# Attention stage: when q is loaded, where the softmax sums are inverted, and the order of small weight loads

**Profiler page.** How to read it: one execution, slowest core, us unless ns; L and a number is a source line. 1 busy time by engine, 2 the same in 40 slices (tenths; PEclk the granted TensorE clock), 3 DMA queues, 4 the chain that set the end, 5 groups by cost and what they waited for, 6 DMA issues and landing times. The chain is left out here.

```text
span 1280.8 us, 27534 instructions
## 1 busy us (share of the span) xinstructions
PE 1171.8 (91%) x7914; PEld 1006.3 (79%) x7914; DVE 834.3 (65%) x1831; ACT 813.4 (64%) x1823; POOL 665.8 (52%) x650
## 2 busy tenths in 40 slices
PE   2799997799999699989999999999997799879998
PEld 1467676688878699989999899989997677667773
DVE  6567886688716577767777777767776546254552
ACT  2267686688837588878888888878885522122210
POOL 0366689988701355645556455555566755053300
PEclk9899999999999899999999999999998999989999
DMA  9999667555566799899898989889996476676001
GB/s 348 412 403 360 234 188 223 186 180 178 161 176 168 241 297 302 277 311 289 278 314 266 306 294 310 289 290 311 314 290 229 146 277 216 198 248 196 1 1 66
DMA packets 223008, 312.93 MB, mean 244 GB/s; under 512 B 20420, under 2 KB 184516, under 8 KB 213828
## 3 DMA queue, kind: packets, MB, share of 16 engines
q1 hardware_dynamic: 201570, 244.00, 57.2%
q0 software_dynamic: 20480, 67.13, 15.6%
q10 hardware_dynamic: 866, 0.79, 0.2%
HBM read 265.57 MB, written 46.27 MB: 243 GB/s over the span
## 5 line engine op out<-in xcount | busy, mean ns | idle before, releaser
L615 POOL DMA_INDIRECT vt<-vcache,v_now x256 | 286.3, 1118 | 70.6 <-issue 57.2
L1057 PE MATMUL o_ps<-probs_t,vt 128*128 128x128 f32 x2048 | 274.3, 278 | 0.7 <-issue 0.7
L1357 DVE CUSTOM_DVE_ANT_0 probs<-s_ps,mask 128x544 f32<-128x544 f32 x256 | 184.0, 719 | 127.7 <-issue 126.8
L1057 PEld LDWEIGHTS o_ps<-probs_t,vt 128*128 128x128 f32 x2048 | 252.7, 194 | 1.7 <-issue 0.9
L870 ACT ACTIVATE probs_t<-pt_ps 128x512 f32<-128x512 f32 x256 | 151.7, 593 | 82.5 <-PE pt_ps L1035 79.1
L888 ACT ACTIVATE probs<-probs,low 128x544 f32<-128x544 f32 x256 | 190.0, 742 | 0.1
L1314 DVE TENSOR_TENSOR k_lo<-kt,k_hi 128x544 fp32r<-128x544 f32 x256 | 185.6, 725 | 4.7 <-ACT k_hi L827 4.7
L1035 PE MATMUL pt_ps<-const,probs 128*128 128x128 f32 x1024 | 156.5, 276 | 28.1 <-ACT probs L888 21.1
L1020 PE MATMUL s_ps<-k_hi,q_hi 128*128 128x288 f32 (+1 forms) x512 | 170.4, 333 | 2.3 <-DVE low L1357 2.3
L827 ACT ACTIVATE k_hi<-kt 128x544 fp32r<-128x544 f32 x256 | 167.0, 653 | 0.0
L957 PE MATMUL proj_ps<-w_hi,x1t_hi 128*128 128x512 f32 x384 | 158.1, 412 | 5.1 <-ACT square L858 2.6
(11 more groups left out here) (117 smaller groups left out, 2209.4 us busy)
## 6 DMA issues: line engine op xcount, KB each, us to landing
kt<-kcache SPq DMA_DIRECT2D x512, 128.0 KB
w_sb<-w SPq DMA_DIRECT2D x33, 1024.0 KB, 11.7
w_raw<-wqkv SPq DMA_DIRECT2D x22, 1024.0 KB, 6.1
qk_scratch<-staged SPq DMA_DIRECT2D x80, 256.0 KB, 3.4
q_raw<-qk_scratch SPq DMA_DIRECT2D x32, 512.0 KB, 7.4
o_scratch<-o_sb SPq DMA_DIRECT2D x31, 512.0 KB
inv_b<-inv_scratch SPq DMA_DIRECT2D x8, 1920.0 KB, 11.4
o_raw<-o_scratch SPq DMA_DIRECT2D x7, 2048.0 KB, 11.5
```

The source lines that it names most:

```text
L615: pool.indirect_dma_start(vt[:, k, j], None, vcache.rearrange("r (f n) -> (r f) n", f=HALVES), bass.IndirectOffsetOnAxis(ap=v_now[:, c, f ...
L1057: last = pe.matmul(o_ps[:, h, 0:P], vt[:, f, j, h * D:(h + 1) * D], probs_t[:, n % 2, j * P:(j + 1) * P], start=(j == 0), stop=False)
L1357: dve.tensor_tensor_reduce(probs[:, n % (2 * PER)], scores_ps, mask[:, n // HK % 2], -SCALE, 3e38, ALU.add, ALU.min, low[:, n % 4:n % 4 + 1])\
```

**Timings so far.**

- time, median of 3 runs: 1288.64 us
- profiled execution, its own time: 1282.67 us
- its span in the trace: 1280.8 us
- granted TensorE clock, mean: 0.981 of full speed
- TensorE busy: 1171.8 us, 91%
- VectorE busy: 834.3 us, 65%
- ScalarE busy: 813.4 us, 64%
- GpSimd busy: 665.8 us, 52%

**Computes.**

```python
q = _rope(_rmsnorm(q, q_norm_w), pos)
k = _rope(_rmsnorm(k, k_norm_w), pos)
kc = k_cache[block_table].reshape(bsz, L, HK, D)
vc = v_cache[block_table].reshape(bsz, L, HK, D)
k_all = jnp.concatenate([kc, k], axis=1)
v_all = jnp.concatenate([vc, v], axis=1)
scores = jnp.einsum('bqhd,bkhd->bhqk', q, k_all) * SCALE
scores = jnp.where(valid[:, None, None, :], scores, -1e+30)
probs = jax.nn.softmax(scores, axis=-1)
o = jnp.einsum('bhqk,bkhd->bqhd', probs, v_all)
x = x + jnp.einsum('bse,de->bsd', o.reshape(bsz, seqlen, HQ * D), Wo)
...
w = weights[subjects]                    # L2: one 32x32 matrix per sequence
x = x + jnp.einsum('bct,bcd->bdt', x, w)
```

**Patch.**

- q of a sequence is loaded one sequence earlier into the buffer that the q just split has left; its load now waits for that split, and stands at the same place in SyncE's program order, behind the new v.
- The sums of each of the first 30 sequences are inverted by VectorE one sequence at a time (128x8 each), and the inverses, no longer the sums, are transposed in the last loop body; VectorE then copies them where it inverted them.
- For the late pairs the reciprocal of a pair's sum comes ahead of the next pair's masked minimum on VectorE, no longer behind it; GpSimd's normalisation covers the 512 cached columns alone, and the 32 new columns are scaled where they are gathered.
- GpSimd divides one head (in two halves) between the late pairs, no longer four; the other three move behind the late pairs. The counts of s_onorm rise by one.
- The 32 small loads of L2's weights (L593) stand behind the last loads of Wo and o, no longer ahead of the third and fourth pair of groups.

The declarations (a tile inverse_q, two semaphores in the place of s_totals, a wider gap tile) are left out below.

```diff
@@ -496,6 +498,9 @@
             for b in range(2, K_KEPT):
                 load_new_k(b, b)
                 load_pages(b, b)
+                if b == 2:
+                    sp.wait_ge(s_qlo, 4)
+                    load_q(3, 1)
 
             def store_o(b, c):
                 sp.wait_ge(s_o, HALVES * (b + 1))
@@ -524,12 +529,12 @@
                         load_pages(b + 2, (m + 2) % K_KEPT)
                         load_new_k(b + 2, (m + 2) % K_KEPT)
                     store_o(b - 2, c)
-                    if not isinstance(t, int) or b + 1 < NB:
-                        sp.wait_ge(s_qlo, 2 * b)
+                    if not isinstance(t, int) or b + 2 < NB:
+                        sp.wait_ge(s_qlo, 2 * (b + 1))
                     sp.wait_ge(s_pvn, HALVES * (b - 1))
                     load_new_v(b, c)
-                    if not isinstance(t, int) or b + 1 < NB:
-                        load_q(b + 1, 1 - c)
+                    if not isinstance(t, int) or b + 2 < NB:
+                        load_q(b + 2, c)
                     if isinstance(t, int) and b == NORMED:
                         for x in range(2):
                             sp.wait_ge(s_ostored[x], 16 * (NORMED - 2) // 2)
@@ -569,7 +574,7 @@
 
             def load_pair(i):
                 for c in range(2):
-                    sp.wait_ge(s_onorm, HEADS * (i - 1) + G * (c + 1))
+                    sp.wait_ge(s_onorm, HEADS * (i - 1) + G * (c + 1) + 1)
                     load_inverse(2 * i + c, c)
                     sp.wait_ge(s_olo, HEADS * (i - 1) + G * (c + 1))
                     load_wo(2 * i + c, c)
@@ -582,6 +587,8 @@
             for c in range(2):
                 sp.wait_ge(s_x1out[c], 16 * NT // 2)
             sp.dma_start(res1[:, :, :], x1_dram.rearrange("(t p) n -> p t n", p=P)).then_inc(s_late, 16)
+            with sp.Fori(2, HK // 2) as i:
+                load_pair(i)
             sp.wait_ge(s_subject, 16)
             sp.wait_ge(s_w2blank, 1)
             for t in range(NT):
@@ -592,8 +599,6 @@
                     q = slice(SEQ * b, SEQ * b + SEQ)
                     sp.dma_start(w2_sb[q, t, q], w2[bass.ds(subj[b], 1)].rearrange("o c d -> (o c) d"))\
                       .then_inc(s_late2, 16)
-            with sp.Fori(2, HK // 2) as i:
-                load_pair(i)
             for t in range(NT):
                 sp.wait_ge(s_final, t + 1)
                 sp.dma_start(out[t * P:(t + 1) * P, :], res1[:, t]).then_inc(s_out, 16)
@@ -660,12 +665,16 @@
                     pool.wait_ge(s_pv, PER * (mine - UNITS_KEPT + 1))
                 if after_start(k - 1):
                     pool.wait_ge(s_nt, k - 1)
-                if isinstance(t, int) and x * PER >= FIRST_LATE and t == NT - 1:
-                    pool.wait_ge(s_norm, PER * (x + 1) - FIRST_LATE)
-                pool.wait_ge(s_exp, PER * (k + 1))
+                late = x * PER - FIRST_LATE
+                if isinstance(t, int) and late >= 0 and t == NT - 1:
+                    pool.wait_ge(s_inv_late, late + PER)
+                    scale = inverse_late[:, late:late + PER].unsqueeze(2)
+                else:
+                    pool.wait_ge(s_exp, PER * (k + 1))
+                    scale = one[:, 0:1].unsqueeze(1)
                 columns = probs[:, x % 2 * PER:x % 2 * PER + PER, L:KEYS]
-                pool.tensor_tensor(new_p[:, x % 2], columns, one[:, 0:1].unsqueeze(1).to_broadcast([P, PER, PSIZE]),
-                                   ALU.mult).then_inc(s_newp, 1)
+                pool.tensor_tensor(new_p[:, x % 2], columns, scale.to_broadcast([P, PER, PSIZE]), ALU.mult)\
+                    .then_inc(s_newp, 1)
                 if rows:
                     rows_of(TB * t + z // HALVES, z // HALVES % 2)
                 if fetch:
@@ -685,8 +694,8 @@
 
                 x = n - FIRST_LATE
                 pool.wait_ge(s_inv_late, x + 1)
-                pool.tensor_tensor(probs[:, n % (2 * PER)], probs[:, n % (2 * PER)],
-                                   inverse_late[:, x:x + 1].to_broadcast([P, KEYS]), ALU.mult)\
+                main = probs[:, n % (2 * PER), 0:L]
+                pool.tensor_tensor(main, main, inverse_late[:, x:x + 1].to_broadcast([P, L]), ALU.mult)\
                     .then_inc(s_norm, 1)
 
             def late_group(x):
@@ -700,13 +709,10 @@
                             pool.wait_ge(s_pv, PER * (GROUPS - UNITS_KEPT))
                         if early % 2 == 1:
                             gather(1, 1, early // 2)
-                    else:
-                        if early == HK:
-                            pool.wait_ge(s_oin[0], 64)
-                        half = NORMED // 2
-                        last = divide(0, (early - HK) // 2, slice(early % 2 * half, early % 2 * half + half))
-                        if early % 2 == 1:
-                            last.then_inc(s_onorm, 1)
+                    elif early in (HK + PER, HK + PER + 2):
+                        pool.wait_ge(s_oin[0], 64)
+                        half = slice(0, NORMED // 2) if early == HK + PER else slice(NORMED // 2, NORMED)
+                        divide(0, 0, half).then_inc(s_onorm, 1)
                 new_columns(NT - 1, x)
 
             tile(0)
@@ -725,7 +731,7 @@
                     pool.wait_ge(s_oin[c], 48 * (i + 1) + (16 if c == 0 else 0))
                 divide(c, g, slice(0, NORMED)).then_inc(s_onorm, 1)
 
-            for n in range(G, HEADS):
+            for n in range(1, HEADS):
                 head(0, n)
             with pool.Fori(1, HK // 2) as i:
                 for n in range(HEADS):
@@ -902,7 +908,7 @@
                 c, g, h = n // G, n % G, HEADS * i + n
                 if isinstance(h, int) and h == 0:
                     act.wait_ge(s_o_late, LATE)
-                act.wait_ge(s_onorm, h + 1)
+                act.wait_ge(s_onorm, h + 2)
                 if after_start(h - 1):
                     act.wait_ge(s_wo, h - 1)
                 act.activation(o_hi[:, n % 2].rearrange("d (b s) -> d b s", s=SEQ),
@@ -1082,9 +1088,10 @@
                     if (n - 3) % PER == PER - 1:
                         new_values((n - 3) % TP // PER, arrived)
                 if isinstance(t, int) and t == NT - 1 and n == TURN_TOTALS:
+                    pe.wait_ge(s_invq, NORMED)
                     for f in range(HALVES):
-                        last = pe.transpose(pt_ps[1][:, f * P:(f + 1) * P], total[:, f * P:(f + 1) * P], ident)
-                    last.then_inc(s_totals, 1)
+                        last = pe.transpose(pt_ps[1][:, f * P:(f + 1) * P], inverse_q[:, f * P:(f + 1) * P], ident)
+                    last.then_inc(s_invturn, 1)
 
             pe.wait_ge(s_blank, 1)
             for n in range(TP):
@@ -1296,7 +1303,7 @@
             for c in range(2):
                 dve.wait_ge(s_x1out[c], 16 * NT // 2)
             dve.memset(mask[:, :, L:], 0.0)
-            dve.memset(total[:, :], 1.0)
+            dve.memset(inverse_q[:, :], 1.0)
             dve.drain()
             dve.memset(low[:, :], 0.0).then_inc(s_blank, 1)
             dve.drain()
@@ -1347,8 +1354,10 @@
                 p = TP * t + n
                 late = isinstance(t, int) and t == NT - 1
                 if late and n == TURN_TOTALS + 1:
-                    dve.wait_ge(s_totals, 1)
-                    dve.reciprocal(inverse[:, :], pt_ps[1][:, 0:HK * NB]).then_inc(s_inv, 1)
+                    dve.wait_ge(s_invturn, 1)
+                    dve.tensor_copy(inverse[:, :], pt_ps[1][:, 0:HK * NB]).then_inc(s_inv, 1)
+                if late and do_pair and n > FIRST_LATE:
+                    invert(n - 1 - FIRST_LATE)
                 if n % PER == PER - 1 and do_o:
                     keep_o(t, n)
                 if do_pair:
@@ -1356,8 +1365,11 @@
                     dve.memset(spare[:, :], 0.0)
                     dve.tensor_tensor_reduce(probs[:, n % (2 * PER)], scores_ps, mask[:, n // HK % 2], -SCALE, 3e38, ALU.add, ALU.min, low[:, n % 4:n % 4 + 1])\
                        .then_inc(s_low, 1)
-                if late and do_pair and n > FIRST_LATE:
-                    invert(n - 1 - FIRST_LATE)
+                if n % HK == 1 and after_start(p - 1) and (not late or n <= FIRST_LATE + 1):
+                    sums, inverses = (x.rearrange("p (k b) -> p k b", b=NB)[:, :, bass.ds(TB * t + n // HK - 1, 1)]
+                                      for x in (total, inverse_q))
+                    dve.wait_ge(s_exp, p - 1)
+                    dve.reciprocal(inverses, sums).then_inc(s_invq, 1)
                 if do_split:
                     split_k(t, n + 2)
                 if n % HK - 1 in Q_SPLITS and not last_sequence(t, n):
```

More of the change, by code:

```diff
@@ L211, in build @@
         total = sb("total", [P, HK * NB])
+        inverse_q = sb("inverse_q", [P, HK * NB])
         kt23 = sb("kt23", [P, 2, SLOTS, HK * PSIZE])
@@ L261, in build @@
         res3 = sc("res3", [P, NT, HID])
-        sc("gap1", [P, 2 * P])
+        sc("gap1", [P, 3 * P])
```

(3 more changed lines are left out.)

**Estimate beforehand.** The prediction took TensorE to bound the kernel nearly everywhere. Its terms, -21 - 3 - 15 - 5 = -44 us, gave 1245 us; with 3 us given back for stalls that only shrink, 1248 us, range 1238 to 1264.

**Outcome.** The kernel now needs 2.4% less time.

| | before | after |
|---|---|---|
| median | 1288.34 us (1280.86 to 1289.52, 4 runs) | 1255.84 us (1253.57 to 1256.93, 4 runs) |
| ratio to before | | 0.9757, 95% interval 0.9718 to 0.9797 |
| span of the profiled execution | 1280.8 us | 1251.7 us |
| granted TensorE clock, mean | 0.981 | 0.986 |

Where the 29.1 us come from is read at three marks that both traces have: the issue of the last load of the new v, the first matmul with Wo, and the first matmul of L2, which follows the last one with Wo.

A forecast was written before the change was run, and what follows sets the result against it.

The forecast's parts named there:

- 3 us given back: Whole kernel: allowance against the summed gain for stalls that only shrink, moving the forecast from 1245 to 1248 us.
- Stage C, small loads moved behind the last loads of o: Stage C: the 12.2 us wait goes (-12 us), plus -2.6 us for the clock; -15 us in all.
- Stage B, q issued a sequence earlier: Stage B: all five TensorE waits for ScalarE's exponentials, 21.1 us in total, go because q gains slack; -21 us.
- -3 us for the clock: Stage B: without its long stall, TensorE avoids a half-speed stretch after restarting; about 3 us returned.
- Late pairs, six half divides off GpSimd and a copy for the reciprocal: Between late pairs: six of eight 1.2 us half divides leave GpSimd, a shorter copy replaces the big reciprocal; -5 us.
- The six half divides return in stage C, "where they hide": Stage C: the half divides moved off the late pairs run here on GpSimd, hidden, with no cost counted.
- Reciprocals per sequence on VectorE: Each sequence: the reciprocals add small work to VectorE, off the path; 0 us.
- The way to slower: SyncE's round: new wait for q's split delays k or v, 2 us in each of 29 sequences, about 1303 us; slower 0.04.

**Why the prediction was right in sign and near in size, and wrong in two steps.**

The forecast was 1248 us (1238 to 1264), the sum of its terms -44 us with 3 us given back; 1255.84 us were measured, 32.5 us less than the kernel before. The main cause of the outcome is two waits of TensorE on loads that SyncE issued late: one of 12.2 us in stage C, removed whole, and 21.1 us in stage B, of which 11.8 us stayed as waits for another load. The total came close because the step on stage B was wrong by about half only; the prediction had no reason for just that half, so its nearness is in part luck, and the room of 16 us above 1248 us took up the miss.

- **Stage C, small loads moved behind the last loads of o: -15 us forecast.** Right. With this part alone the kernel took 1271.45 us for 1285.88 us beside it, 14.7 us less by the ratio (0.9886; 10 to 19 us by its interval), and from 1060 to 1140 us TensorE was busy 77.17 us and not 66.71 us. The 32 loads are now issued 16.5 us before L2 needs them. In the changed kernel's trace stage C gained 12.4 us, as it took on 2 us of a slow first head (24 matmuls in 7.66 us at a granted clock of 0.74, where 24 later ones take 5.64 us).
- **Stage B, q issued a sequence earlier: -21 us for five waits that all go, -3 us for the clock.** This step failed. The waits for q did go, but with this part alone the kernel gained 9.8 us (ratio 0.9924), and TensorE waited 12.7 us for the new v, for which it had not waited before. The step took the wait for a matter of how early q is issued. It was a matter of how fast SyncE gets through its round: 8.4 us for 16 page loads and, before them, a gap of 6 us in which it reads and checks the page numbers, 10.5 to 12 us once in four rounds; 18.5 to 18.7 us a round on average against TensorE's 18.1 us. At the start of the stage, where 48 page loads stand ahead of a new v, lay half of the waits (10.9 us before, 6.3 us after). More slack for one load leaves that untouched, and the next load behind the page loads takes the wait over. With the new v ahead of the page loads the wait went to the store of o (1253.60 us), with both ahead it went back to q (1252.41 us), neither clear of the changed kernel's 1255.84 us; with constant page numbers, which take away the gap of 6 us and that of 11 us and leave the loads, their number and size and their order alone, the kernel took 1235.70 us and stage B had no such wait. The kernel before had shown it: in 550 us of stage B SyncE waited 1.0 us.
- **Late pairs, six half divides off GpSimd and a copy for the reciprocal: -5 us.** Right in size as far as seen; no run had it alone. TensorE's waits for GpSimd between these pairs fell from 11.4 to 4.5 us. With q alone or the small loads alone they stayed at 11.4 us. The traces show 3.7 us less between the last load of the new v and the first matmul with Wo, since 3.6 us came back in front of the first matmul with Wo (next point). The timed runs leave about 7 us, give or take as much, for all that is neither q nor the small loads.
- **The six half divides return in stage C, "where they hide".** Wrong, and small. Three of the moved divides run on GpSimd from 996.96 us for 7.52 us, just while VectorE makes the first two splits of stage C. These took 2.79 and 2.67 us, where 1.22 and 0.68 us are what they took with GpSimd idle: 3.6 us on the path, TensorE idle for 5.4 us, and a slow first head behind it, which may not be all its doing, since with the small loads alone the first head took 7.38 us behind a wait of 1.75 us. The Trainium skill ("SBUF — State Buffer", section "SBUF: two separate sides") says that a VectorE instruction with two SBUF inputs and a GpSimd instruction that reads SBUF exclude each other for their whole length. The lengths agree (three divides in 7.52 us, 2.5 us each), and no run here tried it apart.
- **Reciprocals per sequence on VectorE: 0.** Right as far as seen: with constant page numbers the sequences took 18.1 us with them in place.
- **The way to slower: the wait for the split of q delays the new v and the page loads.** It was not there. Store and new v are 0.7 us apart with and without this wait in between, and with the new v moved ahead of it the kernel took 1258.62 us, no less than 1255.84 us. With constant page numbers this wait held SyncE for 150.9 us in all, and the kernel was the fastest of all.

By the traces the terms are -13.1, -3.7 and -12.4 us for -24, -5 and -15 us: of the 15 us that are missing from the sum, 11 are the term of q.

**What to carry to other kernels.**

When an engine waits for a load, look at the issuing queue before moving the load: if that queue waits for nothing and its round is as long as the consumer's step, an earlier slot for one load only chooses another victim, and what helps is a shorter round (here constant page numbers, which took away the 6 us of reading and checking them and 5 us more at the end of each loop body, were worth 20 us). Count the longest round too, not only the usual one: three rounds of four took 17.0 to 18.2 us against TensorE's 18.1 us, the fourth 21.9 us. A block of independent loads that stands in program order ahead of one that is needed soon puts its whole issue time ahead of it (27.5 us for 32 loads of L2's weights, of which 12.2 us reached TensorE), and moving it costs nothing as long as it lands before its own first use. Work moved off a busy stretch of GpSimd should not land on the first instructions of VectorE's next stage.

**What the runs showed of the hardware.**

- SyncE issued 16 loads with addresses from registers in 8.4 us, about 0.53 us each, and with constant addresses in 8.2 us (means of 13 and 14 rounds between 480 and 900 us): the register addresses cost next to nothing in the issue itself, and what they cost lies in the gap ahead of it. The Trainium skill ("DMA: Bandwidth & Descriptors", section "Issuing engines are not separate DMA queues") calls the time that the sequencer takes to start a DMA usually small beside the DMA; here SyncE's round of issues and page numbers was the limit of stage B, though the DMA engines themselves were busy for 0.88 to 0.89 of the time from 480 to 880 us.
- Once in four rounds, at the end of the loop body, SyncE's gap was 10.5 to 12 us and not 6 us. The 5 us lie between the load of q and the reading of the page numbers. With constant page numbers the gap at that place was 0.5 us, so the 5 us went with the code that reads them, or with its length. The queue that the profile calls q14 instruction moved 1 packet in that gap (608 to 614 us, before and after), and 39 packets from 400 to 940 us in the changed kernel, 12 with constant page numbers; whether these transfers are what SyncE stood still for is not shown.
- Splits of 128x512 and 128x1024 on VectorE took 0.68 and 1.22 us with GpSimd idle, and 2.67 and 2.79 us beside GpSimd's divides.
- Reading 16 page numbers from SBUF into SyncE's registers took 0.98 to 1.68 us in three rounds of stage B; reads of two numbers each in stage A took 0.46 to 0.50 us.
